# Summing graph edges: one gather per sorted tile into a ring, steps added in pairs

### What does this kernel compute?

```python
xn = layernorm(x)
# graph convolution over the edges (row = src, col = dst)
deg = segment_sum(ones, row)
w = dinv_sqrt(deg)[row] * dinv_sqrt(deg)[col]
h = segment_sum(w[:, None] * xn[col], row) @ W + b
gnn = where(h >= 0, h, 0.2 * h)
x = x + gnn + linear_attention_block(xn)     # 8 heads, feed-forward, two layer norms
# mixture of experts on layernorm(x): 8 experts, top 2 of each token
x = x + moe(layernorm(x))
```

### What does the change do?

- GpSimd gathers each of the 416 tiles once, in order, into a ring of 32 slots; its index is the sorted tile itself (`dst_i`), with no copy by ScalarE, and its waits are constants. SyncE counts the landed tiles.
- The path holds three numbers for each step: how many tiles must have landed, the slot in the ring, and the column of `h_all`. TensorE loads them into registers, waits on a register's value, and addresses the ring by register.
- Two steps share a bank: a bf16 matmul by zeros clears its 512 columns, and the second step adds to the same 256 columns as the first or to the next 256. VectorE adds the 512 columns to two neighbouring blocks at once, without the scale; `h_all` starts as the bias divided by the scale, and ScalarE scales each block when the sums are done.
- One VectorE instruction makes the eight selectors of a group, from a relative source number that is gathered for all steps beforehand with matmuls.
- `x` comes back tile by tile on ScalarE's queue; `w1` of the experts is loaded when the feed-forward part is done, half of `w2` when all sums are, and the rest where it was.

```diff
-    for u in range(R):                                  # TensorE, one group
-        pe.wait_ge(gathered[half * R + u], 16 * (turn + 1))
-        pe.wait_ge(hot_ready, g * R + u + 1)
-        if u % 2 == 0 and i_is_late(g):
-            pe.wait_ge(added, g * R + (u + 2 - R))
-        T.matmul(step_sum(u), hot_of[half][u], rows_of[half][u], start=True, stop=True).then_inc(summed, 1)
+    pe.reg_load(upto_tile, steps_at[0:1, 0, ds(g * R, R)])
+    pe.reg_load(slot_of, steps_at[0:1, 1, ds(g * R, R)])
+    for j in range(HALVES):
+        pe.reg_alu(bounded[j], upto_tile[2 * j + 1], UPTO - 1, ALU.bitwise_and)
...
+    pe.wait_ge(hot_ready, g + 1)
+    for j in range(HALVES):
+        u, v = 2 * j, 2 * j + 1
+        if i_is_late(g):
+            pe.wait_ge(added, g * HALVES + (j + 1 - HALVES))
+        T.matmul(bank(4 + j), zero_b[0:1, 0:P], zero_b[0:1, 0:2 * D], start=True, stop=False, skip_group_check=True)
+        pe.wait_ge(landed, least[j])
+        T.matmul(bank(4 + j)[:, 0:D], hots[half][:, u * P:(u + 1) * P], ring[:, ds(slot[u], D)],
+                 start=False, stop=False, skip_group_check=True)
+        other = nc.s_assert_within(pe.snap((need[u] - need[v]) * D + D), 0, D, ...)
+        T.matmul(bank(4 + j)[:, ds(other, D)], hots[half][:, v * P:(v + 1) * P], ring[:, ds(slot[v], D)],
+                 start=False, stop=True, skip_group_check=True).then_inc(summed, 1)
...
-    V.tensor_scalar(hot_of[half][u], iota[:, 0:P], block_at[:, ds(block, 1)],
-                    src_f[:, ds(tile, 1)], ALU.add, ALU.is_equal).then_inc(hot_ready, 1)
-    V.scalar_tensor_tensor(out=block_h, in0=step_sum(u), scalar=deg[:, ds(block, 1)], in1=block_h,
-                           op0=ALU.mult, op1=ALU.add).then_inc(added, 1)
+    V.tensor_tensor(hots[half].rearrange("p (u n) -> p u n", n=P),
+                    rel[:, ds(g * R, R)].unsqueeze(2).broadcast_to([P, R, P]),
+                    iota[:, 0:P].unsqueeze(1).broadcast_to([P, R, P]), ALU.is_equal).then_inc(hot_ready, 1)
+    two = h_all[:, ds(at_block[j], 2 * D)]
+    V.tensor_tensor(two, two, bank(4 + j), ALU.add).then_inc(added, 1)
...
-    pool.wait_ge(idx_ready, g * R + u + 1)              # GpSimd, one step
-    if i_is_late(turn):
-        pool.wait_ge(summed, g * R + (u + 1 - 2 * R))
-    pool.reg_add(bound, zero_reg, NP_ - 1)
-    G.indirect_dma_start(out=rows_of[half][u], out_offset=None, in_=y_table,
-                         in_offset=bass.IndirectOffsetOnAxis(ap=idx_g[:, at:at + 1], axis=0),
-                         bounds_check=bound, oob_is_err=True).then_inc(gathered[at], 16)
+    for t in range(ET):
+        if t > R and t % R == 0:
+            pool.wait_ge(landed, t - R)
+        if t >= RING:
+            pool.wait_ge(summed, -(-(t - RING + NT) // 2))
+        G.indirect_dma_start(out=ring[:, t % RING * D:(t % RING + 1) * D], out_offset=None, in_=y_table,
+                             in_offset=bass.IndirectOffsetOnAxis(ap=dst_i[:, t:t + 1], axis=0),
+                             bounds_check=NP_ - 1, oob_is_err=True).then_inc(gathered[t % (2 * R)], 16)
...
+    act.wait_ge(a_y[0], HALF + 1)                       # ScalarE: w1 ahead of the last sums
     act.dma_start(w1_all.rearrange("p (e k f) -> p e k f", e=E, k=KC),
                   ffn_w1.rearrange("e (k p) f -> p e k f", p=P)).then_inc(s_w1, 16)
...
+    act.wait_ge(added, STEPS // 2)
+    act.wait_ge(based, NT)
+    scaled(0)
+    second_weights(E // 2, E)
+    scaled(1)
...
-    act.dma_start(w2_all.rearrange("p (e k d) -> p e k d", e=E, k=FC), ...)
+    second_weights(0, E // 2)
```

More of the change, by code:

```diff
@@ L75, in gps_layer @@
     PC = -(-STEPS // P)
+    RING = 32
+    UPTO = 512
+    assert ET < UPTO
+    QT = -(-ET // P)
+    HALVES = R // 2
     XT = -(-(2 * N) // P) + E - 1
@@ L146, in gps_layer @@
         y_all = carve(arena_b, at, NT * D)
[L147 to L153, removed]
+        H_AT = E * FC * D + E * F - (NT + 1) * D
+        RING_AT = NT * D + SC
+        ring = carve(arena_b, RING_AT, RING * D)
+        hots_at = RING_AT + RING * D
+        hots = [carve(arena_b, hots_at + b * R * P, R * P) for b in range(2)]
+        x_tile = [carve(arena_b, hots_at + 2 * R * P + b * D, D) for b in range(2)]
+        assert hots_at + 2 * R * P + 2 * D <= H_AT
+        rel_at = at + NT * D
+        srcT = carve(arena_b, rel_at, QT * P)
+        here = carve(arena_b, rel_at + QT * P, QT * STEPS)
+        spread = here[:, 0:PC * P]
+        assert rel_at + QT * (P + STEPS) <= H_AT
         iota_lo = carve(arena_b, at, LO_F, BF16)
         iota_hi = carve(arena_b, at + LO_F, HI_F, BF16)
-        h_all = carve(arena_b, H_AT, NT * D)
+        h_all = carve(arena_b, H_AT, (NT + 1) * D)
         assert at + max(LO_F + HI_F, NT * D) <= H_AT and E * FC * D + E * FC <= H_AT
@@ L165, in gps_layer @@
         scoresT = carve(arena_w, 2 * UP * D, UP * P)
-        rows_g = [carve(arena_w, at + u * D, D) for u in range(R)]; at += R * D
-        hot_g = [carve(arena_w, at + u * P, P) for u in range(R)]; at += R * P
+        zero_w = carve(arena_w, at, D); at += D
+        zero_b = carve(arena_w, 4 * D, D, BF16)
+        path = carve(arena_w, at, 3 * PC * P, I32)[0:1]
+        at = 4 * D + R * (D + P)
         work = [[carve(arena_w, at + (3 * b + k) * D, D) for k in range(3)] for b in range(2)]; at += 6 * D
-        zero_w = rows_g[0]
-        rows_of, hot_of = (rows_g, rows_odd), (hot_g, hot_odd)
+        dst_i = carve(arena_w, at, ET, I32); at += ET
+        rel = carve(arena_w, at, STEPS); at += STEPS
         e0, EB = 4 * D + D, -(-EC // 2)
@@ L205, in gps_layer @@
         ones_b = sb("ones_b", [P, P], BF16)
-        block_at = sb("block_at", [P, NT])
         tile_f = sb("tile_f", [P, PC])
         tile_i = sb("tile_i", [P, PC], I32)
-        path = sb("path", [1, PC * P], I32)
-        idx_g = sb("idx_g", [P, 2 * R], I32)
+        where_i = sb("where_i", [P, PC, 3], I32)
+        step_at = sb("step_at", [P, PC])
+        part_no = sb("part_no", [P, QT])
         stats = sb("stats", [P, NT, 6])
@@ L346, in repeat @@
                 body(i)
-        def step_sum(u):
-            return ps[:, 4 + u // 2, (u % 2) * D:(u % 2 + 1) * D]
+        steps_at = path.rearrange("a (s three) -> a three s", three=3)
         def i_is_late(t):
@@ L498, in _ @@
             ch.link(V.tensor_copy(key_i, cols_s[0][:, 0:ET]))
-            ch.link(V.tensor_single_scalar(dst_i, key_i, (1 << DBITS) - 1, ALU.bitwise_and))
-            ch.link(V.tensor_single_scalar(tmp_i, key_i, DBITS, ALU.logical_shift_right))
-            ch.link(V.tensor_copy(src_f, tmp_i))
+            V.tensor_single_scalar(dst_i, key_i, (1 << DBITS) - 1, ALU.bitwise_and).then_inc(s_dst, 1)
             ch.link(V.tensor_single_scalar(tmp_i, key_i, DBITS + 7, ALU.logical_shift_right))
-            ch.link(V.tensor_copy(cmp_f, tmp_i))
             dve.wait_ge(s_const, 3)
-            V.tensor_tensor(end_f[:, 0:ET - 1], cmp_f[:, 0:ET - 1], iota[:, 0:ET - 1],
+            V.tensor_tensor(end_f[:, 0:ET - 1], tmp_i[:, 0:ET - 1], iota[:, 0:ET - 1],
                             ALU.add).then_inc(s_path, 1)
+            ch.link(V.tensor_single_scalar(key_i, key_i, DBITS, ALU.logical_shift_right))
+            V.scalar_tensor_tensor(out=src_f, in0=iota[:, 0:ET], scalar=float(P), in1=key_i,
+                                   op0=ALU.mult, op1=ALU.add).then_inc(s_srcf, 1)
             dve.wait_ge(s_last, 1)
@@ L513, in _ @@
                 ch.link(V.tensor_reduce(tile_f[:, c:c + 1], cmp_f[:, 0:ET - 1], AX.X, ALU.add))
-            V.tensor_copy(tile_i[:, :], tile_f[:, :]).then_inc(s_tiles, 1)
+            dve.wait_ge(s_ytab, 32)
+            V.tensor_tensor(spread.rearrange("p (c n) -> p c n", n=P),
+                            ident[:, :].unsqueeze(1).broadcast_to([P, PC, P]),
+                            tile_f[:, :].unsqueeze(2).broadcast_to([P, PC, P]), ALU.mult).then_inc(s_spread, 1)
+            ch.count(V.tensor_copy(tile_i[:, :], tile_f[:, :]))
+            V.tensor_scalar(where_i[:, :, 0], tile_f[:, :], 1.0, None, ALU.add).then_inc(s_tiles, 1)
+            V.scalar_tensor_tensor(out=where_i[:, :, 2], in0=tile_f[:, :], scalar=-float(D), in1=step_at[:, :],
+                                   op0=ALU.mult, op1=ALU.add).then_inc(s_tiles, 1)
+            dve.wait_ge(s_dve0, ch.n)
+            ch.link(V.tensor_single_scalar(tile_i[:, :], tile_i[:, :], RING - 1, ALU.bitwise_and))
+            V.tensor_single_scalar(where_i[:, :, 1], tile_i[:, :], 8, ALU.logical_shift_left).then_inc(s_tiles, 1)
+            dve.wait_ge(s_where, 1)
+            for q in range(QT):
+                n = min(P, ET - q * P)
+                V.tensor_scalar(here[0:n, q * STEPS:(q + 1) * STEPS], bank(2)[0:n, 0:STEPS], part_no[0:n, q:q + 1], None,
+                                ALU.is_equal).then_inc(s_here, 1)
+            dve.wait_ge(s_rel, 1)
+            V.scalar_tensor_tensor(out=rel, in0=iota[:, 0:STEPS], scalar=-float(P), in1=bank(3)[:, 0:STEPS],
```

(180 more changed lines are left out.)

61 lines of the change are left out of this document (28 added, 33 removed).

### What did one profiled run look like?

The page is one execution under the profiler, slowest core; times in us unless marked ns, Lnnn a source line. Parts: engine busy times, 40 slices in busy tenths (PEclk is TensorE's granted clock), DMA queues, the critical chain, the costliest instruction groups (busy, mean ns, idle before and its releaser), DMA issues.

```text
span 1400.2 us, 23922 instructions
## 1 busy us (share of the span) xinstructions
PE 1049.8 (75%) x5436; PEld 839.6 (60%) x5437; DVE 876.6 (63%) x2291; ACT 369.2 (26%) x1287; POOL 738.1 (53%) x686
## 2 busy tenths in 40 slices
PE   0597888646777777777877774442999999999994
PEld 0596665423434444555666563222999999999993
DVE  7765778847777777876778778783344444444441
ACT  1003555311121111322322220050333233333231
POOL 4002555457777777777777777301344444444431
PEclk9999999867777776898788887675999999999997
DMA  6000001153333333333333333497122222222224
GB/s 172 0 1 1 1 1 60 34 156 101 98 101 97 101 98 99 101 98 101 98 99 100 98 101 96 188 353 178 32 34 35 38 38 38 38 34 35 38 38 106
DMA packets 78155, 113.29 MB, mean 81 GB/s; under 512 B 26749, under 2 KB 59745, under 8 KB 77922
## 3 DMA queue, kind: packets, MB, share of 16 engines
q0 software_dynamic: 31872, 72.62, 21.0%
q1 hardware_dynamic: 35970, 23.44, 5.9%
q10 hardware_dynamic: 10272, 16.78, 3.5%
HBM read 95.26 MB, written 20.74 MB: 83 GB/s over the span
## 4 chain that ended last, share of the span: by engine, by line
PE 48%; DVE 20%; issue 10%; DMA 7%; POOL 6%; DVEq 5%; ACT 1%; POOLq 1%; ACTq 0%; SPq 0%
PE ps L1148 14%; PE ps L1157 14%; PE ps L1014 5%; PE ps L915 4%; DVE arena_b L547 3%; DVE arena_b L396 3%; DMA arena_w<-y_table,idx_g 3%; POOL arena_b L1413 3%; DVE arena_b L397 3%; POOL arena_w L1413 3%; DMA arena_b<-y_table,idx_g 3%; PE ps L943 2%; DVE arena_w L540 2%; DVE arena_b L540 2%; DVEq L531 2%
## 5 line engine op out<-in xcount | busy, mean ns | idle before, releaser
L547 DVE SCALAR_TENSOR_TENSOR arena_b<-ps,deg,arena_b 128x256 f32 (+1 forms) x440 | 212.7, 484 | 132.8 <-PE ps L1014 91.4
L1413 POOL DMA_INDIRECT arena_w<-y_table,idx_g x224 | 228.7, 1021 | 91.5 <-issue 39.0
L1413 POOL DMA_INDIRECT arena_b<-y_table,idx_g x216 | 220.5, 1021 | 65.9 <-issue 35.7
L1448 POOL DMA_INDIRECT x_rows<-arena_w,token_of x56 | 112.9, 2016 | 224.0 <-DVE arena_w L878 216.8
L1148 PEld LDWEIGHTS ps<-arena_w,arena_b 128*128 128x128 f32 x1792 | 209.9, 193 | 2.8
L1148 PE MATMUL ps<-arena_w,arena_b 128*128 128x128 f32 x1792 | 210.1, 276 | 0.0
L1014 PE MATMUL ps<-arena_w 128*128 128x256 f32 x448 | 159.9, 488 | 62.0 <-DMA arena_w<-y_table,idx_g 33.5
L1157 PE MATMUL ps<-arena_b,arena_w 128*128 x896 | 202.5, 379 | 0.0
L1323 ACT ACTIVATE arena_w<-ps,arena_b 128x128 f32<-128x128 f32 x448 | 128.1, 369 | 268.3 <-PE ps L1148 268.2
L1014 PE MATMUL ps<-arena_b 128*128 128x256 f32 x432 | 149.4, 477 | 61.5 <-DMA arena_b<-y_table,idx_g 29.0
L1244 ACT ACTIVATE idx_g<-arena_a 128x1 int32 x440 | 85.9, 203 | 359.0 <-DMA arena_w<-y_table,idx_g 169.6
(11 more groups left out here) (214 smaller groups left out, 1316.2 us busy)
## 6 DMA issues: line engine op xcount, KB each, us to landing
arena_a<-in_L_ffn_W ACTq DMA_DIRECT2D x1, 8192.0 KB, 26.3
arena_b<-in_L_ffn_W ACTq DMA_DIRECT2D x1, 8192.0 KB, 38.0
x_rows<-arena_b SPq DMA_DIRECT2D x10, 640.0 KB, 11.9
arena_b<-in_x SPq DMA_DIRECT2D x2, 3072.0 KB
arena_w<-y_table,idx_g POOLq DMA_INDIRECT x224, 2.8
arena_b<-y_table,idx_g POOLq DMA_INDIRECT x216
out_x<-x_rows SPq DMA_DIRECT2D x1, 3125.0 KB, 12.3
y_table<-arena_b SPq DMA_DIRECT2D x1, 2048.0 KB, 9.1
```

What stands on the lines that cost most here:

```text
L547: V.scalar_tensor_tensor(out=block_h, in0=step_sum(u), scalar=deg[:, ds(block, 1)], in1=block_h, op0=ALU.mult, op1=ALU.add).then_inc(added, 1)
L1413: G.indirect_dma_start(out=rows_of[half][u], out_offset=None, in_=y_table, in_offset=bass.IndirectOffsetOnAxis(ap=idx_g[:, at:at + 1], axi ...
L1448: G.indirect_dma_start(out=x2_rows, out_offset=bass.IndirectOffsetOnAxis(ap=token_of[:, t:t + 1], axis=0), in_=yt[b], in_offset=None, boun ...
```

### How fast was the old version?

| what | before |
|---|---|
| median of 3 runs | 1402.42 us (1402.39 to 1404.07) |
| the profiled execution: its time, its span | 1402.07 us, 1400.2 us |
| busy over the span: TensorE, VectorE, GpSimd, ScalarE | 1049.8, 876.6, 738.1, 369.2 us |
| busy in 400 to 500 us (attention and sums): TensorE, VectorE, GpSimd, ScalarE | 73.56, 75.69, 76.82, 19.06 us |
| busy in 700 to 800 us (feed-forward and sums): the same | 76.02, 80.21, 77.11, 27.57 us |
| granted TensorE clock in these two stretches | 0.72, 0.83 |
| busy in 1100 to 1400 us (experts): TensorE, VectorE, GpSimd | 280.66, 114.09, 118.30 us |

### What was predicted before the run?

The prediction took GpSimd's gathers to pace the edge sums. From 1402 us it took 100 for the sums and 8 behind them, about 1295, stated as 1300 us, range 1248 to 1350.

### What happened to the run time?

The kernel now needs 6.5% more time.

The kernel became slower: 1494.07 us (1491.67 to 1496.83, 4 runs) against 1402.41 us, a ratio of 1.065 (95% interval 1.063 to 1.067). That is 92 us more, where about 100 us less was forecast.

What follows compares the result with a forecast made beforehand.

Steps and rivals of the forecast that it cites:

- the price of TensorE's extra work: Edge sums: four clearing matmuls and a group's register loads added to eight matmuls; part of the gain lost beside feed-forward, unsized.
- its gain of about 100 us: Edge sums: they end near 790 us instead of 893, about 100 us earlier.
- 17 from their earlier start: Start of the edge sums: gathers no longer wait for the path's memory round trip, start some 17 us earlier.
- eight matmuls of about 0.48 us: TensorE's group in the edge sums: eight matmuls of about 0.48 us, as before the change.
- The rival: Edge sums: register loads, register waits and clearing matmuls hold 55 groups to 12 us each, ending near 1470 us; slower 0.05.
- The gathers at 1.2 us each: GpSimd in the edge sums: 416 gathers, part of the 0.30 us gap gone, 1.2 us each, about 500 us.
- VectorE's wide add: VectorE in the edge sums: a pair's add estimated at 0.7 us; 4 us in all per eight steps.
- its wide selector: VectorE in the edge sums: one wide selector per eight steps, estimated at 1.2 us.
- 8 x (0.48 + 0.36): VectorE in the edge sums before the change: 6.8 us per eight steps.
- the scaling on ScalarE: Behind the edge sums: the late scaling by degree on ScalarE costs about 2 us.
- the wait before the experts: Behind the edge sums: the 19.4 us before the experts lose perhaps 10 us, half the weights being already loaded.

Runs made afterwards that it cites:

- the four variants: Kernel after the change with flat register loads, 1374.06 us; without clearing and steered column, 1397.40; both, 1369.41; without steered column but clearing kept, 1460.01.

### Why was the prediction wrong?

**The main cause.** In the second half of the edge sums, beside the feed-forward tiles, TensorE's own queue became the limit. A group of eight steps took 15.4 us there, where eight gathers had taken 10.6 us before the change; beside the attention tiles it took 9.9 us and nothing was lost. The largest single part is register loading. Each group begins with two loads of eight words on TensorE's queue; the words of one field lie 12 bytes apart, and each load took 1.93 us. With the same values copied into flat rows a load took 0.59 us, a group beside the feed-forward tiles 10.5 us, and this alone brought the kernel from 1494.1 to 1374.1 us, 120 us back and below the 1402.0 of before. The second part is the pair of steps: without the clearing matmul and the steered column, the strided loads kept, the kernel took 1397.4 us; with the clearing put back, 1460.0 us. With both parts removed it took 1369.4 us. The two gains do not add up, since either removal alone brings TensorE near the pace of the gathers.

**The step that failed: the price of TensorE's extra work.** The forecast added four clearing matmuls and the register loads to TensorE's group, and expected them to "take part of the gain back" in the feed-forward half. The place was right, but it put no price on either term and took nothing off: its gain of about 100 us is 576 - 500 = 76 us from the gathers and 17 from their earlier start, rounded up. Between 700 and 800 us TensorE had been busy for 76 of 100 us, so it had some 2.5 us to spare in a group of 10.6. The two loads alone come to 2 x 1.93 = 3.9 us of its queue. The first runs under the tile's own matmuls; the second, with 1.1 us of register operations behind it, leaves TensorE idle for about 3.1 us in nearly every feed-forward tile. The price of a load could have been asked of the trace of before, where VectorE's load of eight neighbouring words took 0.60 us; that it triples when the words are 12 bytes apart, no row of before showed. A clearing matmul took 0.38 us at the full clock and 0.60 at the lower one, 107 us over the sums, and removing them gave 63. The steps' own term, "eight matmuls of about 0.48 us", was misread: 0.48 us is the mean of one of the two overlapping matmul records of a step (874 records between 300 and 880 us). Back to back at the full clock eight steps took 3.62 us before the change, so the term was near the truth there by luck.

**The rival was named, with too small a chance.** The forecast's strongest way to slower was that register loads, register waits and clearing matmuls hold every group to 12 us, ending near 1470 us, with a chance of 0.05. That is the mechanism that came, at 1494 us. Its 12 us is near the mean of 12.6 us, but not every group was held: the mean is made of 9.9 and 15.4 us. No sum of a tile's own matmuls, eight edge steps, four clearings and the loads stood behind the 12 us or behind the chance.

**The gathers at 1.2 us each: wrong as well.** The forecast expected constant waits and no register addition to shorten the 0.30 us between two gathers. The gap stayed at 0.30 us. A gather became longer, 1.05 us in the mean against 1.02 before, since one that starts while VectorE's new wide selector runs is held up, to 2.06 us at most. So 416 gathers take at least 416 x (1.05 + 0.30) = 562 us, not 500. This alone would have missed: with both of TensorE's costs removed, and the gathers pacing again, the kernel took 1369.4 us, not 1300. What the rest of the change is worth here is thus some 33 us.

**The clock.** TensorE ran at a lower granted clock in the feed-forward half, 0.77 against 0.86 before, with 3 us of idle in nearly every tile; with flat loads it was 0.92. A pair took 2.54 us in a stretch at a granted clock of 0.52, nearly all of it at 1.2 GHz, and 1.38 us at 1.00, 2.4 GHz. With flat loads a feed-forward group became 15.4 - 10.5 = 4.9 us shorter, though the two loads together are only 2 x 1.34 = 2.7 us shorter. The faster clock is the likely source of the rest; no run separates the two.

**What was right.** The gathers began 16.6 us earlier (274.0 against 290.6 us; 17 was forecast), but this only filled the ring: the first edge matmul started at 296.5 us, against 297.2 before. VectorE's wide add took 0.69 us and its wide selector 1.23 (0.7 and 1.2), and it left the critical stretch: 158 us busy from 300 to 580 us, 207 before. (Eight steps of VectorE before, 8 x (0.48 + 0.36), are 6.7 us and not the 6.8 of the forecast, which changes nothing.) From the first leaky ReLU to the first expert transposes the kernel took 63.8 us, 78.2 before (the scaling on ScalarE adds 4 us ahead of it, where 2 was forecast); the wait before the experts fell from 19.4 to 5.1 us, more than the 10 us forecast. All of this was off the path, or small, beside TensorE's 15.4 us.

**Open.** The early load of `w1` delayed a tile of `x` by 12.5 us near the end of the sums after the change, and by 13.0 to 14.6 us in the four variants; what the end would gain without that wait was not tried.

### What carries over to other kernels?

When a change takes work off two engines and hands bookkeeping to a third, add up the third's whole group, register loads and extra matmuls included, against the room that the present pace leaves it: here it had about 2.5 us to spare in a group, and the loads alone came to 3.9. Do this for each stretch by itself, since a mean over the run can hide the one that limits. Lay values that are loaded into registers in bulk side by side, one field after another: fields interleaved for one convenient transfer cost three times as much at each load. And look for the price of a register load in the sequencer's own rows, since busy times leave it out and it appears only as idle time on "issue".

### What did the runs show of the hardware that was not expected?

- A load of eight registers took 0.59 to 0.60 us from neighbouring words and 1.93 us from words 12 bytes apart; four words 24 bytes apart took 0.955 us on VectorE. That is about 0.24 us for each separate word.
- GpSimd's gap between two gathers stayed 0.30 us with constant waits and no register arithmetic in between but one 29 ns move.
- Whether VectorE's 128x1024 selector holds up a gather depends on which starts first. In the kernel after the change and the four variants, none of the 199 gathers that started before a selector they met took over 1.02 us. Of the 203 that started with more than 0.2 us of a selector left to run, 196 took longer, by that remainder less about 0.13 us: 2.06 us instead of 1.01 with 1.18 us left. The first case, from the timeline of the kernel after the change:

```profile
703.57 1.01 POOL L1468 DMA_INDIRECT arena_b<-y_table,arena_w  x1 [0.30 <-PE ps L1062]
703.65 1.23 DVE L561 TENSOR_TENSOR arena_b<-arena_w,arena_b 128x1024 f32<-128x1024 f32 x1 [1.79 <-PE ps L1062]
```

  The selector reads two operands from SBUF. The Trainium skill, page "GPSIMD Engine Reference", section "1. Specifications", says that GpSimd shares its SBUF interfaces with VectorE and meets contention with VectorE instructions that have two SBUF inputs; the trace agrees for gathers that start while the selector runs.
